# Token scales of an eight-bit FFN turned to four rows and spread by a DRAM round trip, in place of a diagonal fp32 product

## What was changed

VectorE no longer builds the 128 x 512 diagonal but multiplies the four reciprocals of a partition by 127 (`F_r127`). TensorE turns these by one fp32 product with the identity into four rows of 128, in a part of bank 7 that the transposes don't use. ScalarE copies the 4 x 128 out, and SyncE writes them to DRAM and reads them back with a broadcast over all partitions straight into `F_sbc`. The steps also move in the slots: the transposes of the maxima from slot 3 to 2, `token_max` from 4 to 3, `token_scales` from 5 to 3, the fp32 product from 7 to 4, ScalarE's copy from 8 to 4.

```diff
--- before.py
+++ after.py
...
@@ -175,7 +176,8 @@
     F_Mn = F_("F_Mn", [128, 512], BF16)
     F_A = F_("F_A", [128, 512], BF16)
     F_u8 = [F_(f"F_u8_{i}", [128, 4, 128], I8) for i in range(3)]
-    F_diag = F_("F_diag", [128, 4, 128], F32)
+    F_r127 = F_("F_r127", [128, 4], F32)
+    F_rt = F_("F_rt", [4, 128], F32)
     F_xt2 = F_("F_xt2", [128, E], F32)
     F_amax = F_("F_amax", [128, 4], F32)
     F_clip = F_("F_clip", [128, 4], F32)
@@ -257,9 +259,10 @@
     mx_done = signal("mx_done"); mn_done = signal("mn_done")
     A_done = signal("A_done"); A_tr = signal("A_tr")
     amax_done = signal("amax_done"); clip_done = signal("clip_done")
-    rec_done = signal("rec_done"); diag_done = signal("diag_done")
-    osc_done = signal("osc_done"); sbc_mm = signal("sbc_mm")
-    sbc_done = signal("sbc_done")
+    rec_done = signal("rec_done"); r127_done = signal("r127_done")
+    rt_mm = signal("rt_mm"); rt_done = signal("rt_done")
+    osc_done = signal("osc_done"); rec_stored = signal("rec_stored")
+    sbc_in = signals("sbc_in", 2)
     u8_done = signal("u8_done"); gq_done = signal("gq_done")
     w2_mm = signal("w2_mm")
     xt_in = signals("xt_in", NXT); res_done = signal("res_done")
@@ -406,6 +409,16 @@
             sp.dma_start(out=out_d[b, it * 128:(it + 1) * 128, :],
                          in_=F_xt[j % NXT][:]).then_inc(out_stored[j % NXT], 16)
 
+        def spread_scales(c):
+            sp.wait_ge(rt_done, c + 1)
+            sp.dma_start(out=s_rec[c].rearrange("(j p) -> j p", p=128), in_=F_rt[:]
+                         ).then_inc(rec_stored, 16)
+            sp.wait_ge(rec_stored, 16 * (c + 1))
+            if c >= 2:
+                sp.wait_ge(u8_done, HCH * (c - 1))
+            sp.dma_start(out=F_sbc[c % 2][:], in_=s_rec[c].partition_broadcast(128)
+                         ).then_inc(sbc_in[c % 2], 16)
+
         load_tokens(0)
         load_tokens(1)
         sp.wait_ge(wtern_done, 64)
@@ -418,6 +431,8 @@
         for c in range(NC + 2):
             if 1 <= c < NC - 1:
                 load_tokens(c + 1)
+            if 1 <= c <= NC:
+                spread_scales(c - 1)
             for j in range(max(0, 4 * c - 6), min(NTILE, 4 * c - 2)):
                 if j == NTILE - 1:
                     store_last()
@@ -619,19 +634,19 @@
         def max_transposes(c):
             pe.wait_ge(A_done, c + 1)
             if c:
-                pe.wait_ge(sbc_done, c)
+                pe.wait_ge(amax_done, c)
             for j in range(4):
                 mm = pe.transpose(out=X7[:, j * 128:(j + 1) * 128],
                                   in_=F_A[:, j * 128:(j + 1) * 128],
                                   identity=iden_bf[:])
             mm.then_inc(A_tr, 1)
 
-        def spread_scales(c):
-            pe.wait_ge(diag_done, c + 1)
-            pe.wait_ge(amax_done, c + 1)
-            pe.matmul(out=B[7][:], lhsT=full127[:],
-                      rhs=F_diag[:].rearrange("p j t -> p (j t)"),
-                      start=True, stop=True).then_inc(sbc_mm, 1)
+        def turn_scales(c):
+            pe.wait_ge(r127_done, c + 1)
+            if c:
+                pe.wait_ge(rt_done, c)
+            pe.matmul(out=B[7][0:4, 256:384], lhsT=F_r127[:], rhs=iden_f[:],
+                      start=True, stop=True).then_inc(rt_mm, 1)
 
         def last_columns(c, t, kk):
             def accumulate(q, cs):
@@ -685,12 +700,12 @@
             step = w2_step_of(n)
             if step:
                 w2_step(*step)
-            c = scales_at(n, 3)
+            c = scales_at(n, 2)
             if c is not None:
                 max_transposes(c)
-            c = scales_at(n, 7)
+            c = scales_at(n, 4)
             if c is not None:
-                spread_scales(c)
+                turn_scales(c)
 
     def vector_program(dve):
         dve.wait_ge(iota_done, 1)
@@ -971,16 +986,13 @@
                               scalar2=None, op0=ALU.max).then_inc(clip_done, 1)
             dve.wait_ge(clip_done, c + 1)
             if c:
-                dve.wait_ge(diag_done, c)
+                dve.wait_ge(r127_done, c)
             dve.reciprocal(out=F_rec[:], in_=F_clip[:]).then_inc(rec_done, 1)
             dve.wait_ge(rec_done, c + 1)
             if c:
-                dve.wait_ge(sbc_mm, c)
-            dve.tensor_tensor(
-                out=F_diag[:],
-                in0=iden_f[:].unsqueeze(1).to_broadcast([128, 4, 128]),
-                in1=F_rec[:].unsqueeze(2).to_broadcast([128, 4, 128]),
-                op=ALU.mult).then_inc(diag_done, 1)
+                dve.wait_ge(rt_mm, c)
+            dve.tensor_scalar(out=F_r127[:], in0=F_rec[:], scalar1=127.0,
+                              scalar2=None, op0=ALU.mult).then_inc(r127_done, 1)
             if c >= 2:
                 dve.wait_ge(res_done, 8 * (c - 1))
             dve.tensor_scalar(out=F_osc[c % 2][:], in0=F_clip[:],
@@ -991,7 +1003,7 @@
             t, kk = divmod(k, 8)
             q = HCH * c + k
             if k == 0:
-                dve.wait_ge(sbc_done, c + 1)
+                dve.wait_ge(sbc_in[c % 2], 16 * (c // 2 + 1))
                 dve.wait_ge(g_done, HCH * (c + 1))
             if q >= 3:
                 dve.wait_ge(gq_done, q - 2)
@@ -1067,11 +1079,9 @@
             step = w2_step_of(n + 2)
             if step:
                 quantise(*step)
-            c = scales_at(n, 4)
+            c = scales_at(n, 3)
             if c is not None:
                 token_max(c)
-            c = scales_at(n, 5)
-            if c is not None:
                 token_scales(c)
             if n == 2:
                 quantise_row(NR - 1)
@@ -1212,10 +1222,10 @@
                      in_=F_u8[q % 3][:]).then_inc(gq_done, 1)
 
         def copy_scales(c):
-            act.wait_ge(sbc_mm, c + 1)
-            if c >= 2:
-                act.wait_ge(u8_done, HCH * (c - 1))
-            act.copy(out=F_sbc[c % 2][:], in_=B[7][:]).then_inc(sbc_done, 1)
+            act.wait_ge(rt_mm, c + 1)
+            if c:
+                act.wait_ge(rec_stored, 16 * c)
+            act.copy(out=F_rt[:], in_=B[7][0:4, 256:384]).then_inc(rt_done, 1)
 
         def normalise(j, h):
             xt = F_xt[j % NXT][:, h * 512:(h + 1) * 512]
@@ -1240,7 +1250,7 @@
                 xq_to_bf16(NR - 1)
             if n == 7:
                 maxima_out(1, B[0])
-            c = scales_at(n, 8)
+            c = scales_at(n, 4)
             if c is not None:
                 copy_scales(c)
             for h in range(2):
```

More of the change, by code:

```diff
@@ L73, in build_program @@
     s_m1 = dscr("s_m1", [NB * T], F32)
+    s_rec = dscr("s_rec", [NC, 512], F32)
     mem = Mem(nc, SBUF_CAP)
```

## What the kernel has to compute

```python
def act_quant(x):
    scale = 127.0 / jnp.clip(jnp.max(jnp.abs(x), axis=-1, keepdims=True), 1e-05)
    return jnp.clip(jnp.round(x * scale), -128, 127) / scale

def bit_linear(x, w):
    xq = x + jax.lax.stop_gradient(act_quant(x) - x)
    wq = w + jax.lax.stop_gradient(weight_quant(w) - w)
    return jnp.einsum('bsd,hd->bsh', xq, wq)

h = bit_linear(x, w1)                                   # 1024 -> 4096
h = depthwise_conv1d(h.transpose(0, 2, 1), conv_w, conv_b)
h = _silu(h.transpose(0, 2, 1))
y = bit_linear(h, w2)                                   # 4096 -> 1024

x = _layernorm(x + attention(x, ...))
x = _layernorm(x + ffn(x, w1, conv_w, conv_b, w2))
```

## Where the time went without the edit

| what | before |
|---|---|
| median of three runs | 1511.26 us |
| the profiled execution's own time; its span on the slowest core | 1514.22 us; 1512.7 us |
| TensorE busy, of the span | 1427.1 us, 94% |
| VectorE, ScalarE, GpSimd busy | 77%, 63%, 43% |
| TensorE busy from 700 to 1421 us | over 99.9%, granted clock 1.00 |
| VectorE busy from 1197 to 1309 us | 103.08 of 112.00 us |
| distance of one slot there | 3.45 us, 16 matmuls |
| last chunk: copy into `F_sbc`; first quantise after it | at 1439.01 us; at 1439.84 us |
| last chunk: TensorE after its fp32 product | from 1438.70 us on 108 matmuls without a wait |

### Profiler output for the unedited kernel

How to read it: one execution, slowest core, us unless ns; L and a number is a source line. 1 busy time by engine, 2 the same in 40 slices (tenths; PEclk the granted TensorE clock), 3 DMA queues, 4 the chain that set the end, 5 groups by cost and what they waited for, 6 DMA issues and landing times.

```text
span 1512.7 us, 28953 instructions; the slowest of 8 cores (1499.4 to 1512.7 us)
## 1 busy us (share of the span) xinstructions
PE 1427.1 (94%) x7226; PEld 658.2 (44%) x7226; DVE 1160.7 (77%) x2088; ACT 956.0 (63%) x1427; POOL 654.2 (43%) x1068
## 2 busy tenths in 40 slices
PE   6899999999999977779999999999999999999996
PEld 2444444444444533224444444444444444444444
DVE  1047766738877857889898898898899899898853
ACT  0125544426776537877777777777777777777642
POOL 7001112101112227876665665565656566545311
PEclk9899999999999889999999999999999999999998
DMA  9976888847777782010021021021031030010111
GB/s 130 162 201 208 240 264 252 269 135 236 241 269 256 258 225 84 1 36 1 29 63 57 29 74 47 29 78 43 29 80 41 29 92 29 29 57 29 56 70 43
DMA packets 83669, 170.29 MB, mean 113 GB/s; under 512 B 39040, under 2 KB 41376, under 8 KB 83504
## 3 DMA queue, kind: packets, MB, share of 16 engines
q1 hardware_dynamic: 67056, 128.57, 27.2%
q0 software_dynamic: 16448, 39.87, 11.1%
HBM read 132.72 MB, written 41.96 MB: 115 GB/s over the span
## 4 chain that ended last, share of the span: by engine, by line
PE 75%; DMA 7%; DVE 7%; issue 5%; ACT 3%; POOL 1%; DVEq 1%; SPq 0%; ACTq 0%; POOLq 0%
PE scores L672 27%; PE bank L613 25%; PE scores L476 6%; PE bank L452 5%; PE bank L501 5%; PE bank L440 4%; DMA STA<-w1t 3%; DMA STA<-w2t 2%; DVE F_y L925 2%; ACT F_g L1202 2%; DMA WqB<-wq 1%; DVE misc L816 1%; DMA s_xln<-XS 1%; DMA F_xq<-s_xq 1%; DVE V L724 1%
## 5 line engine op out<-in xcount | busy, mean ns | idle before, releaser
L613 PE MATMUL bank<-F_xq,W1q 128*128 128x512 bf16 (+1 forms) x2048 | 489.2, 383 | 26.5 <-DVE F_hs L916 18.9
L672 PE MATMUL scores<-W2q,F_g 128*128 128x512 fp8e4 x1984 | 463.8, 379 | 4.7 <-ACT F_g L1211 4.7
L1351 POOL TENSOR_TENSOR F_y<-F_y,F_z 128x512 f32<-128x512 f32 (+1 forms) x256 | 349.0, 1363 | 252.0 <-ACT F_z L1190 251.8
L613 PEld LDWEIGHTS bank<-F_xq,W1q 128*128 128x128 fp8e4 x2048 | 199.8, 99 | 281.6 <-issue 54.0
L672 PEld LDWEIGHTS scores<-W2q,F_g 128*128 128x128 bf16 x1984 | 193.7, 98 | 240.4 <-issue 8.1
L1182 ACT ACTIVATE F_y<-F_hs,cols 128x512 f32<-128x512 f32 x256 | 184.4, 720 | 157.0 <-DVE F_hs L916 140.3
L916 DVE TENSOR_TENSOR F_hs<-bank,F_m 128x512 f32<-128x512 f32 (+1 forms) x256 | 175.1, 684 | 67.4 <-PE bank L613 56.8
L1202 ACT ACTIVATE F_g<-F_y,cols 128x512 bf16<-128x512 f32 x256 | 183.9, 719 | 36.6 <-DVE F_y L925 35.3
L925 DVE SCALAR_TENSOR_TENSOR F_y<-F_hs,cols,F_y 128x512 f32<-128x512 f32 (+1 forms) x256 | 191.4, 747 | 1.8 <-POOL F_y L1351 1.6
L1000 DVE TENSOR_TENSOR F_u<-F_g,F_sbc 128x512 int8<-128x512 bf16 x256 | 190.5, 748 | 2.1 <-ACT F_sbc L1218 2.1
L1211 ACT CAST F_g<-F_u 128x512 bf16<-128x512 int8 x256 | 154.6, 605 | 47.1 <-DVE F_u L1000 46.8
(11 more groups left out here) (135 smaller groups left out, 1387.0 us busy)
## 6 DMA issues: line engine op xcount, KB each, us to landing
STA<-w1t SPq DMA_DIRECT2D x64, 512.0 KB, 6.9
STA<-w2t SPq DMA_DIRECT2D x48, 512.0 KB, 6.6
XS<-x SPq DMA_DIRECT2D x32, 512.0 KB, 4.2
s_xln<-XS POOLq DMA_DIRECT2D x32, 512.0 KB, 6.2
F_xt<-s_xln SPq DMA_DIRECT2D x32, 512.0 KB, 3.4
out<-F_xt SPq DMA_DIRECT2D x31, 512.0 KB, 2.6
XT<-xt POOLq DMA_DIRECT2D x32, 256.0 KB, 16.6
s_xq<-XQ POOLq DMA_DIRECT2D x32, 256.0 KB, 6.2
```

The lines of the kernel that those rows point to most:

```text
L613: mm = pe.matmul(out=B[4 + (n + 2) % 3][:, 0:w], lhsT=W1q[:, e8, s * 128:(s + 1) * 128], rhs=F_xq[c % 2][:, e8, 512 - w:512], start=(e8 == ...
L672: mm = pe.matmul(out=B[2 * (j % 2) + h][:], lhsT=F_g[:, grow(c, cs), t * 128:(t + 1) * 128], rhs=W2q[:, cs, h * 512:(h + 1) * 512], start= ...
L1351: pool.tensor_tensor(out=y, in0=y, in1=F_z[n % 2][:, a:512], op=ALU.add).then_inc(tap0_done, 1)
```

## Forecast, written ahead of the run

The prediction took TensorE, over 99.9% busy from 700 to 1421 us, as the bound. A 5.1 us gain against 3 to 8 us of boundary waits and 0 to 1 us in the last chunk gave about +0.5: 1511.8 us, range 1507.0 to 1515.5.

## Measured

The kernel needs nearly the same time, 0.24% more.

The change makes the kernel slower: the ratio to the kernel before is 1.0024, with a 95% interval of 1.0013 to 1.0035, which is 3.6 us (2.0 to 5.3) on 1511.3 us, so about 1515 us. The medians of all 22 runs of each, 1516.9 and 1511.5 us, contain executions in which one die ran at a lower clock; the ratio leaves them out.

What follows compares the result with a forecast made beforehand.

Steps and rivals of the forecast that it cites:

- the case that had 0.25: Whole kernel: slower by over 0.2%, chance 0.25, against 0.55 for within 0.2% and 0.2 for faster by over 0.2%.
- The terms of the sum: Whole kernel: 5.1 us gained, 3 to 8 us taken back at boundaries, 0 to 1 us last-chunk wait; about +0.5 us.
- the last chunk: Last chunk: `F_sbc` full near 1441 us, over a microsecond later than before; TensorE waits 0 to 1 us.
- the -4 given as the lower end: Whole kernel: the sum of gains and waits was put at about +0.5 us, between -4 and +4.
- The wait at the product: End of slot 228: TensorE waits 0.4 to 1.3 us for VectorE's chain; six full boundaries lose 3 to 8 us.
- The upper bound: Wait at the product: if the clip takes 1.24 instead of 0.16 us, the operand comes at about 1327.5 or later.
- The saving of the product: TensorE's fp32 product: 0.22 us for 128 columns against 0.86 for 512, saving 0.64 us per chunk, 5.1 us in all.
- The first chunk: Chunk 0: only counted among eight chunks that each save 0.64 us; no wait of its own was forecast.
- The trip through DRAM: Store plus broadcast read: about 6.3 us plus issue, hidden in steady chunks within some 15 us; late in the last chunk.

## Looking back

### Why the prediction came near, and where it fell short

**What was forecast.** About 1511.8 us, between 1507.0 and 1515.5, with the best chance for a difference within 0.2% and a quarter for slower. The kernel came out 0.24% slower, about 1515 us: inside the range, near its top, and in the case that had 0.25, though the interval (0.13 to 0.35%) reaches across the 0.2%. The terms of the sum, -5.1 us for the smaller product, 3 to 8 us for the waits and 0 to 1 us for the last chunk, add up to -2.1 us at the least; the -4 given as the lower end does not follow from them.

**The wait at the product, right.** The forecast said that TensorE would wait 0.4 to 1.3 us at each of six full boundaries (the changes from one chunk of tokens to the next while hidden tiles are still being made), because the product in slot 4 stands right behind VectorE's maximum, clip, reciprocal and multiply. It waited 0.97 us at the first of them and 0.65 to 0.70 us at the others. The upper bound stood on a clip of 1.24 us, as in the kernel before; in the new place it took 0.43 us at all six. With the product put one slot later in those six chunks the wait was gone and a full chunk took 111.15 us in place of 111.90 (111.59 before the change).

**The saving of the product, mis-sized.** The term was 0.64 us for each of eight chunks, from 0.86 us for 512 columns and 0.22 for 128, scaled by columns. Where nothing held it up, the small product still occupied 0.40 us, so the saving is 0.46 us, 3.7 in place of 5.1 us. With the wait on top the place costs 1.17 us against 0.86.

**The first chunk, left out.** The sum had six full boundaries and the last chunk and nothing for chunk 0, beyond counting its product as saved. This is the step that failed, and it is the larger part of the slowdown: 3.6 of the 4.8 us by which the traces got longer from the first hidden matmul to the last one of the second product (that of the activations with `w2`), against 1.9 us for the six boundaries and 0.7 us given back in the last chunk. That the kernel still came out inside the range is owed to the range's width and not to a term for this. Around chunk 0's scales TensorE is not yet the bottleneck. Before, it waited 2.61 us ahead of the transposes of the maxima, 4.79 us ahead of the fp32 product and 1.88 us ahead of the second product; after, 5.09, 2.96 and 4.95 us. The last of these stands right ahead of the first matmul that is on the critical path, and the granted clock in the next 3.4 us was 0.50: eight matmuls took 3.37 us in place of 1.73 and the next eight 2.39. When 72 small matmuls whose output nobody reads were put into that idle time and all else stayed, the clock was 1.00 and the stretch lost 2.3 us on every core (83.5 to 81.15 us). The Trainium skill describes such a fall in "TensorE: Matmul & The Clock Gate", section "HAM oscillation — how this bites in real kernels": a wait of some length lets the clock fall, and the work behind it starts cold. The trace agrees, with 4.95 us of wait and a clock of 0.50 behind it.

**The trip through DRAM, right.** It was put at about 6.3 us and issue, hidden in the full chunks, and about a microsecond late in the last. In the last chunk 6.7 us passed from the store's issue to the first quantise, VectorE waited 3.9 us, and the first quantise began 0.8 us later than before, counted from the longest of TensorE's waits there (14.46 us in place of 13.63). TensorE did not wait more than before. In the full chunks nothing waited for it. The trip hides only because the steps moved forward: with the new way in the old slots, VectorE waited at all eight boundaries, 28.7 us in all, and the kernel was 1.33% slower than before.

**The main cause.** The early slots made the kernel slower, not the round trip. With the old 512-column product and no round trip, the new slots alone made the kernel 0.82% slower. Two of their prices were taken away one by one: the wait of TensorE for VectorE's chain at six full boundaries (0.75 us each; with the product one slot later there the kernel measured 0.9992 of the one before, interval 0.9968 to 1.0017), and the half clock at the start of the second product (2.3 us in the traces of all eight cores). With both removed the kernel measured 0.9983 of the one before (0.9954 to 1.0012), so a gain from the new way itself is likely but not beyond its interval.

**The stretch ahead of the second product.** Up to its first matmul the changed kernel takes 121.5 us where the one before takes 119.7, medians of eight cores that spread from 119.9 to 122.8 after. The traces put most of this behind the transposes of the maxima. From there to the second product it took 25.3 to 26.1 us before; after, four cores took 25.8 to 26.2 us and the other four 27.6 to 27.8. On these four the granted clock in the 7 us behind TensorE's wait of 5.09 us was 0.61 to 0.66, and VectorE waited 3.4 to 3.6 us for TensorE's hidden tiles; on the others the clock was 0.69 to 0.79 and the wait at most 1.5 us. With the new way in the old slots the wait ahead of the transposes was 2.61 us, as before the change, the clock 0.76 to 1.00, and VectorE did not wait for TensorE in this stretch on any core. So the early slots are behind this part too, by the same way through the clock.

**What stays open.** That last link is read from traces; no run filled the wait ahead of the transposes. Why the clock fell further on four of the cores, and why the clip took 0.43 us in its new place and 1.24 in the old one, is not shown.

### What to carry to other kernels

Moving a step forward to hide a latency moves it closer to what feeds it: on an engine that is full and runs in order, count the feeding chain link by link against the place, and move the step no further than the latency needs. Look at the pipeline's fill with the same care as at its steady part; idle time there costs nothing, but where it stands decides whether the first work on the critical path runs at full or at half clock. And a small fp32 product isn't cheap in proportion to its columns: here a quarter of the columns took nearly half the time.

### What the runs showed of the hardware

- **Idle time that costs no time itself can lower the clock of what comes next.** After 4.95 us without a matmul eight 512-column matmuls took 3.37 us; after 0.93 us without one they took 1.73, at a granted clock of 1.00. In the kernel before, a wait of 1.88 us there left the clock at 1.00 as well.
- **A store of 2 KB to DRAM can be quick.** From the issue of the four-row store to the issue of the read that waits for it passed 1.24 us in chunk 0 (660.48 to 661.72 us) and 1.29 us in chunk 6, where SyncE's program loads no new tokens ahead of it. Behind the token load, a transposing read and a 256 KB one, the same pair took 3.03 us in chunk 1 (772.47 to 775.50), and behind a 512 KB load in the last chunk 3.20 us (1432.91 to 1436.11). The Trainium skill, "DMA: Bandwidth & Descriptors", section "Anatomy of one DMA — SWDGE (gpsimd) path", puts a fixed cost of about 2.0 us on a DMA issued by GpSimd, most of it the receipt of the write. The stores here are issued by SyncE, so that figure is not theirs; measured from issue to issue are 1.24 and 1.29 us with no DMA issued just ahead of them and 3.03 and 3.20 us with one.
- **A 128-column fp32 product held TensorE for 0.40 us** where nothing held it up (its weights have 4 columns), a 512-column one for 0.86 us (128 columns).
- **The same small VectorE instruction can take very different times by its place.** The clip of 128x4 fp32 values took 1.24 us at the six full boundaries before and 0.16 us in the first and last chunk; in the changed kernel, right behind the maximum that it reads, it took 0.43 us at the six boundaries and 0.17 us in the last chunk.
